# Two 16-head attentions rewritten in row tiles, by batch, with two rotating flip banks

**Trace summary.** How to read it: one execution, slowest core, us unless ns; L and a number is a source line. 1 busy time by engine, 2 the same in 40 slices (tenths; PEclk the granted TensorE clock), 3 DMA queues, 4 the chain that set the end, 5 groups by cost and what they waited for, 6 DMA issues and landing times. The chain is left out here.

```text
span 2147.1 us, 32025 instructions
## 1 busy us (share of the span) xinstructions
PE 1751.5 (82%) x10645; PEld 1178.5 (55%) x10645; DVE 1256.1 (59%) x3003; ACT 758.9 (35%) x1335; POOL 558.4 (26%) x486
## 2 busy tenths in 40 slices
PE   4899998959999799994777877688889988947980
PEld 2555555546666477772444444456666666634570
DVE  2565666546666465653888788765555666565331
ACT  1222222235555333331444444344444444411240
POOL 1343444334343011102343344110000000034205
PEclk9999999989999899997999999899999999957995
DMA  3500000000000000000000000000000000002213
GB/s 99 169 5 5 5 5 5 6 6 6 6 6 0 1 0 0 0 0 20 1 0 0 0 0 0 4 1 3 3 3 3 3 3 3 1 1 80 78 45 93
DMA packets 55216, 35.85 MB, mean 17 GB/s; under 512 B 14004, under 2 KB 50686, under 8 KB 55038
## 3 DMA queue, kind: packets, MB, share of 16 engines
q1 hardware_dynamic: 53118, 31.01, 5.2%
q0 software_dynamic: 2048, 4.20, 0.7%
HBM read 23.64 MB, written 11.55 MB: 16 GB/s over the span
## 5 line engine op out<-in xcount | busy, mean ns | idle before, releaser
L799 POOL TENSOR_TENSOR s_own<-s_kT,w_s_head_of 128x616 f32<-128x616 f32 (+1 forms) x128 | 208.8, 1644 | 274.2 <-DVE s_kT L872 116.6
L700 PE MATMUL bank<-ident,s_p 128*77 128x128 f32 (+1 forms) x1536 | 208.7, 280 | 69.1 <-ACT s_p L677 37.2
L709 ACT COPY s_pT<-bank 77x512 f32<-77x512 f32 (+1 forms) x384 | 205.4, 584 | 140.7 <-PE bank L700 140.6
L700 PEld LDWEIGHTS bank<-ident,s_p 128*77 128x77 f32 (+1 forms) x1536 | 174.6, 147 | 131.7 <-issue 62.3
L962 PE MATMUL bank<-s_own,s_qT 128*128 128x308 f32 (+1 forms) x512 | 207.1, 529 | 23.4 <-POOL s_own L799 21.3
L677 ACT ACTIVATE s_p<-s_p 128x616 f32<-128x616 f32 (+1 forms) x192 | 159.7, 832 | 139.3 <-DVE s_p L667 121.3
L135 POOL TENSOR_TENSOR s_ln_variance<-s_ln_moments,ln_eps 128x4 f32<-128x4 f32 x56 | 11.2, 200 | 725.4 <-DVE s_ln_moments L129 725.4
L1609 PEld LDWEIGHTS bank<-s_v,s_pT 77*128 77x128 f32 x1024 | 123.7, 192 | 34.4 <-issue 18.1
L654 DVE TENSOR_REDUCE s_peak<-bank 128x8 f32<-128x616 f32 x128 | 101.6, 794 | 61.2 <-PE bank L962 53.2
L1130 ACT ACTIVATE s_hT<-bank,w_s_b 128x512 f32<-128x512 f32 x128 | 87.9, 687 | 139.6 <-PE bank L1243 138.1
L1582 PE MATMUL bank<-s_vo,s_ctxT 128*77 128x512 f32 x256 | 132.1, 597 | 5.4 <-ACT s_v L1487 5.4
(11 more groups left out here) (234 smaller groups left out, 3131.8 us busy)
## 6 DMA issues: line engine op xcount, KB each, us to landing
sorted_tokens<-s_rows SPq DMA_DIRECT2D x1, 3072.0 KB, 12.9
routed_tokens<-s_xnT SPq DMA_DIRECT2D x12, 256.0 KB, 2.3
s_ctxT<-ctxT SPq DMA_DIRECT2D x16, 154.0 KB, 2.2
w_s_gateup<-s_gateup SPq DMA_DIRECT2D x1, 2048.0 KB
out<-x_all SPq DMA_DIRECT2D x8, 256.0 KB, 2.6
lam_scratch<-s_soft SPq DMA_DIRECT2D x8, 128.0 KB, 1.7
s_lam<-lam_scratch SPq DMA_DIRECT2D x64, 16.0 KB, 1.7
w_s_w1T<-s_w1T SPq DMA_DIRECT2D x1, 1024.0 KB
```

Source lines behind the costliest of these rows:

```text
L700: last = nc.tensor.transpose(self.core.bank[0:self.keys, FLIP + q % 2, j * T:(j + 1) * T], self.p[:, u % 2, 4 * (q % 2) + j, :], self.core ...
L709: self.nc.scalar.copy(self.pT[0:self.keys, u % 2, h:h + 4, :].rearrange("m h t -> m (h t)"), self.core.bank[0:self.keys, FLIP + q % 2, :]) ...
L799: nc.gpsimd.tensor_tensor(own[:, u % 2, :, :], kT[:, u // 2, :].unsqueeze(1).to_broadcast([P, HU, keys]), t["head_of"][:, h:h + HU].unsque ...
```

**Old kernel.**

| what | value |
|---|---|
| time, median of 2 runs | 2149.91 us (2148.98 to 2150.85) |
| profiled execution | 2149.33 us, span 2147.1 us |
| busy in the span: TensorE, VectorE, ScalarE, GpSimd | 1751.5, 1256.1, 758.9, 558.4 us |
| stretch of the cross attention looked at | 470 to 700 us |
| stretch of the self attention looked at | 1010 to 1370 us |
| cross attention, flips of the weighed sums (L982) and of the outputs (L988) | 18.4 us and 8.2 us for 30 batches |
| cross attention, flips of the weights (L700) and their copies (L709) | 65.0 us and 63.8 us for 30 batches |
| self attention, VectorE: bias (L661), maximum (L665) | 77.9 us x64, 78.1 us x64 |

**Task.**

```python
# stage 2: x = x + xattn(layernorm(x), ctx); 77 keys
q = (x1 @ Wq.T + bq); k = (x2 @ Wk.T + bk); v = (x2 @ Wv.T + bv)   # 16 heads of 8
scores = einsum('bhnd,bhmd->bhnm', q, k) / sqrt(8)
o = einsum('bhnm,bhmd->bhnd', softmax(scores), v)
out = o.transpose(0, 2, 1, 3).reshape(b, n, 128) @ Wo.T + bo
# stage 4: x = x + attn(layernorm(x)); 128 keys, pos_bias of [16, 128, 128]
logits = einsum('bihd,bjhd->bhij', q, k) / sqrt(8) + pos_bias
out = einsum('bhij,bjhd->bihd', softmax(logits), v).reshape(B, S, D) @ Wout.T
```

**Change tried.**

- A batch is now the unit. Its scores are four matmuls, each of 32 rows of the array (four heads) into a bank of its own; `own` holds four heads of each row tile at once.
- The weights of all 16 heads are flipped in one piece at the end of a step, in two banks that take turns among all flips and projections. In a step TensorE computes the scores of one batch, the output of the batch three back, weighs the batch two back and then flips the weights of the batch one back.
- The weighing writes the sums in place, features in partitions, by accumulating four matmuls per column tile; a second set of matmuls against ones writes the sums of the weights. The copies and flips of the weighed sums and of the outputs are gone. The reciprocal is now taken of 128x128.
- In the self attention the subtraction of the maximum is done by GpSimd.
- Scaling the normalized x and keeping q, k and v out of PSUM are done by ScalarE. The bias of v is folded into the bias of the output.
- The loops are unrolled over all batches.

```diff
-LANE = P // 4
+LANES = 4
+LANE = P // LANES
+STEP = LANE + DH
 
 
 def narrow_constants():
-
-    return (np.arange(D)[:, None] // DH == np.arange(H)[None, :]).astype(np.float32)
+    row = np.arange(P)[:, None] % LANE // DH
+    return (row == np.arange(LANES)[None, :]).astype(np.float32)
...
-        v = sbuf(s + "_v", [P, G, H, LANE])
-        weighedT = sbuf(s + "_weighedT", [P, H // 4, T])
-        inverse = sbuf(s + "_inverse", [P, 2, H])
-        o = sbuf(s + "_o", [P, 2, D])
+        own = sbuf(s + "_own", [P, 2, LANES, keys])
+        p = sbuf(s + "_p", [P, 2, H, keys])
+        peak = sbuf(s + "_peak", [P, 2, H])
+        pT = sbuf(s + "_pT", [P, 2, H, T])
+        v = sbuf(s + "_v", [P, G, LANES, LANES * STEP])
+        ones = sbuf(s + "_ones", [P, LANES * STEP])
+        inverse = sbuf(s + "_inverse", [P, T])
...
+        for user in ("xn", "k", "q"):
+            take(user, 0)
+        for step in range(BATCH + 1):
+            g = step // G + 1
+            if step % G == 3 and g < GROUPS:
+                take("k", g)
+            for part in range(2):
+                if step:
+                    take("p", step - 1, 2 * part)
+                    take("p", step - 1, 2 * part + 1)
+                if part == 0 and step % G == 3 and g < GROUPS:
+                    take("q", g)
+                if part == 0 and step % G == 1 and step < BATCH:
+                    take("v", step // G)
+            if step % G == 2 and g < GROUPS:
+                take("xn", g)
+
+        def flip_bank(*user):
+            return FLIP + place[user] % 2
...
+                def own_of(b):
+                    pool.wait_ge(drained, place["k", b // G] + 1)
+                    if b >= 2:
+                        pool.wait_ge(scored, b - 1)
+                    nc.gpsimd.tensor_tensor(own[:, b % 2, :, :],
+                                            kT[:, b % G, :].unsqueeze(1).to_broadcast([P, LANES, keys]),
+                                            t["lane_of"][:, :].unsqueeze(2).to_broadcast([P, LANES, keys]),
                                             ALU.mult).then_inc(own_ready, 1)
...
+                def lower(b):
+                    for u in range(2):
+                        pool.wait_ge(peak_ready, 2 * b + u + 1)
+                        part = p[:, b % 2, HU * u:HU * (u + 1), :]
+                        nc.gpsimd.tensor_tensor(
+                            part, part, peak[:, b % 2, HU * u:HU * (u + 1)].unsqueeze(2).to_broadcast([P, HU, keys]),
+                            ALU.subtract).then_inc(lowered, 1)
...
+                for step in range(BATCH + 1):
+                    b, g = step - 1, step // G + 1
+                    if b >= 0:
+                        exp_of(b, 0)
+                    if step % G == 3 and g < GROUPS:
+                        keep_k(g)
+                    if b >= 0:
+                        exp_of(b, 1)
+                        keep_pT(b, 0)
+                    if step % G == 3 and g < GROUPS:
+                        keep_q(g)
+                    if step % G == 1 and step < BATCH:
+                        keep_v(step // G)
+                    if b >= 0:
+                        keep_pT(b, 1)
+                    if step % G == 1 and g < GROUPS:
+                        xn_of(g)
+                    if step % G == 2 and g < GROUPS:
+                        keep_xnT(g)
...
+                def head_outputs(b):
+                    dve.wait_ge(weighed, b + 1)
+                    nc.vector.reciprocal(inverse[:, :], bank[:, SUMS, B:B + T]).then_inc(inverse_ready, 1)
+                    dve.wait_ge(inverse_ready, b + 1)
+                    if b >= 2:
+                        dve.wait_ge(out_done, b - 1)
+                    nc.vector.tensor_tensor(oT[:, b % 2, :], bank[:, SUMS, A:A + T], inverse[:, :],
                                             ALU.mult).then_inc(o_ready, 1)
...
+                for step in range(BATCH + 3):
+                    g = step // G + 1
+                    if step < BATCH:
+                        soften(step)
+                    if step >= 3:
+                        add_to_x(step - 3)
+                    if 2 <= step < BATCH + 2:
+                        head_outputs(step - 2)
+                    if step % G == 0 and g < GROUPS:
+                        moments_of(g)
...
+                def scores_of(b):
+                    pe.wait_ge(drained, place["q", b // G] + 1)
+                    pe.wait_ge(own_ready, b + 1)
+                    if b:
+                        pe.wait_ge(scores_read, 2 * b)
+                    for r in range(LANES):
+                        rows = slice(LANE * r, LANE * (r + 1))
+                        last = nc.tensor.matmul(bank[:, SCORE + r, 0:LANES * keys],
+                                                qT[rows, b % G * T:(b % G + 1) * T],
+                                                own[rows, b % 2, :, :].rearrange("p j m -> p (j m)"), start=True,
+                                                stop=True, tile_position=(LANE * r, 0))
+                    last.then_inc(scored, 1)
+
+                def flip_p(b, part):
+                    pe.wait_ge(exp_ready, 2 * b + part + 1)
+                    for q in (2 * part, 2 * part + 1):
+                        into = fill("p", b, q)
+                        for j in range(4):
+                            last = nc.tensor.transpose(bank[0:keys, into, j * T:(j + 1) * T],
+                                                       p[:, b % 2, 4 * q + j, :], core.ident[:, :])
+                        last.then_inc(filled, 1)
+
+                def weigh(b):
+
+                    pe.wait_ge(drained, max(place["p", b, 3], place["v", b // G]) + 1)
+                    pe.wait_ge(ones_ready, 1)
+                    if b:
+                        pe.wait_ge(o_ready, b)
+                    for at_column, of_lane in ((A, lambda r, j: v[0:keys, b % G, r, LANE * j:LANE * (j + 1)]),
+                                               (B, lambda r, j: ones[0:keys, LANE * j:LANE * (j + 1)])):
+                        for j in range(LANES):
+                            for r in range(LANES):
+                                last = nc.tensor.matmul(
+                                    bank[LANE * r:LANE * (r + 1), SUMS, at_column:at_column + T], of_lane(r, j),
+                                    pT[0:keys, b % 2, LANES * r + j, :], start=(j == 0), stop=(j == LANES - 1),
+                                    tile_position=(0, LANE * r))
+                    last.then_inc(weighed, 1)
...
+                for step in range(BATCH + 3):
+                    g = step // G + 1
+                    if step < BATCH:
+                        scores_of(step)
+                    if step % G == 3 and g < GROUPS:
+                        project_k(g)
+                    if step >= 3:
+                        output_of(step - 3)
+                    if 2 <= step < BATCH + 2:
+                        weigh(step - 2)
+                    if 1 <= step <= BATCH:
+                        flip_p(step - 1, 0)
+                    if step % G == 3 and g < GROUPS:
+                        project_q(g)
+                    if step % G == 1 and step < BATCH:
+                        project_v(step // G)
+                    if 1 <= step <= BATCH:
+                        flip_p(step - 1, 1)
+                    if step % G == 2 and g < GROUPS:
+                        flip_xn(g)
```

More of the change, by code:

```diff
@@ L739, in narrow_attention @@
     keys = M if cross else T
+    scale = float(DH) ** -0.5
     with ExitStack() as local:
@@ L743, in sbuf @@
             return local.enter_context(nc.sbuf_tensor(name, shape, dtype))
-        ln = Norm(core, sbuf, s + "_ln")
-        sm = Softmax(core, sbuf, s, keys, bias)
-        source = sbuf(s + "_ctxT", [P, GM]) if cross else ln.xnT
+        stats = sbuf(s + "_stats", [P, G, 6])
+        moments = sbuf(s + "_moments", [P, G, 2])
+        variance = sbuf(s + "_variance", [P, G])
+        rstd = sbuf(s + "_rstd", [P, G])
+        minus_mean = sbuf(s + "_minus_mean", [P, G])
+        shift = sbuf(s + "_shift", [P, G])
@@ L757, in narrow_attention @@
[L757 to L766, removed]
@@ new lines, in narrow_attention @@
+        cleared = sem(s + "_cleared")
+        ones_ready = sem(s + "_ones_ready")
+        bq_ready = sem(s + "_bq_ready")
+        stats_ready = sem(s + "_stats_ready")
+        moments_ready = sem(s + "_moments_ready")
+        variance_ready = sem(s + "_variance_ready")
+        rstd_ready = sem(s + "_rstd_ready")
+        shift_ready = sem(s + "_shift_ready")
+        minus_mean_ready = sem(s + "_minus_mean_ready")
+        bv_ready = sem(s + "_bv_ready")
+        bias_done = sem(s + "_bias_done")
@@ new lines, in narrow_attention @@
+        bo_ready = sem(s + "_bo_ready")
+        xn_ready = sem(s + "_xn_ready")
+        ctx_landed = sem(s + "_ctx_landed")
+        own_ready = sem(s + "_own_ready")
+        filled = sem(s + "_filled")
```

(171 more changed lines are left out.)

230 lines of the change are left out of this document (74 added, 156 removed).

**Outcome.** Faster: a run takes 8.1% less time than it did.

The kernel takes 1976.74 us, median of 2 runs (1974.62 to 1978.86), against 2149.91 us before: 0.9195 of it, 95% interval 0.9149 to 0.924. The profiled execution took 1974.62 us with a span of 1972.8 us. So 173 us are gone, all of them in the two stages that were changed. A stage is counted from ScalarE's table load at its start to ScalarE's first work of the next stage: another table load behind the cross attention, and the instruction on `w_s_gate` behind the self attention. Columns: start us, us, engine, line and operation, count, and in brackets the idle time before.

The account below looks back on a forecast made before the run. TensorE was taken to bound the cross attention, VectorE to be fuller in the self attention, with TensorE close. Savings of 25 us and 120 us, together 145, gave 2005 us, range 1965 to 2055.

Parts of the forecast that it names:

- the scores in four row tiles: TensorE, scores of a batch: if the tiles overlap, 2.5 to 0.7 us in cross attention, 4.0 to about 1.0 in self attention.
- the subtraction's move from VectorE to GpSimd: Self attention: VectorE loses 2 x 1.32 us a batch; GpSimd needs 4.1 plus 1.0 us, below TensorE and VectorE.
- the length of a self attention batch after the change: Self attention: the larger of TensorE and VectorE with some waiting, 7.4 us against 11.4 before; 120 us saved after fill and drain.
- moving the keeping and the scaling to ScalarE: Self attention, VectorE: this work leaves it, 0.7 us less a batch, towards about 7.0 us.
- The reciprocal, booked at +0.8: Self attention, VectorE: a dearer reciprocal of 128 columns, estimated at 1.0 us where 16 columns took 250 ns.
- TensorE's need: Self attention: TensorE's work a batch after the change, roughly 7.2 us, once the scores fall to about 1.0 us.
- the ones: TensorE, cross attention: matmuls against ones repeat the weighing and add 1.3 us a batch.
- The cross attention's step: Cross attention, bound by TensorE: 7.6 - 1.8 + 1.3 - 0.9 + 0.4 = 6.6 us a batch; 25 us saved after fill and drain.
- The flips in one piece: Cross attention, TensorE: two banks alternate with ScalarE's copies, about +0.4 us a batch.
- Fill and drain: Both stages: a longer pipeline start and end costs about 7 us in cross attention and 8 us in self attention.
- Waits put at nothing: Self attention: step taken as the larger engine, roughly 7.2 us, with some waiting, 7.4 us.
- The strongest way to slower: Row tiles run serially, weighing twice as dear: steps near 10.9 and 12.1 us, about 2275 us; chance of slower 0.03.

**Why the prediction was right, and where it was mis-sized.**

The forecast was 2005 us (1965 to 2055); the kernel took 1976.7 us, 173 us less than before where 145 were expected. A step below is the time of one batch in the steady part of a stage; each stage has 32 of them.

**Main cause: the scores in four row tiles.** It was expected that four matmuls of 32 rows overlap. They do: the scores of a batch fell from 2.5 to 0.80 us of TensorE in the cross attention and from 4.0 to 1.14 us in the self attention. With full rows put back into the changed kernel (which then computes sums over four heads at the same shapes), it took 2078.4 us, about 100 us more; the cross attention became 39.6 us longer and the self attention 64.9. In the cross attention this is the whole gain: with full rows the stage took 267.7 us, 264.9 before the change. With the subtraction put back as well the kernel took 2085.2 us, so the two together are about 108 of the 173 us; the rest is told below under the waits.

**The self attention needed two reliefs,** the row tiles for TensorE and the subtraction's move from VectorE to GpSimd. The step of 11.4 us was expected to fall to 7.4, with TensorE and VectorE close to each other. This held: with the subtraction put back on VectorE alone the kernel took 2020.0 us and VectorE was busy 8.44 of 8.48 us of a step. With both put back the stage took 323.3 us, with the subtraction alone moved to GpSimd 314.4, with the row tiles alone 295.5, with both 249.6. Single reliefs bring 9 and 28 us, the pair 74. GpSimd was put at 4.1 plus 1.0 us a batch, below both, and has 102.99/20 = 5.15.

**The step that was mis-sized is the length of a self attention batch after the change, 7.4 us; it is 7.05.** VectorE's work was put at 7.0 us and is 6.24: moving the keeping and the scaling to ScalarE was booked at 0.7 us a batch, but the scaling had taken 17.8 us of VectorE for 28 batches (693 ns an instruction, against 339 in the cross attention) and the three copies out of PSUM 14.4 us, together 1.15 us a batch. The reciprocal, booked at +0.8, went from 250 to 949 ns, so +0.7. That leaves 9.5 - 2.6 + 0.7 - 1.15 = 6.4; the last 0.2 us is that the records of instructions in a row overlap (54 additions of the bias, 1217 ns each, fill 63.4 us, 1.17 each). TensorE's need was put at roughly 7.2 us without a sum. The terms of the cross attention give 280.03/31.6 = 8.9, less 3.0 for the scores, plus 1.3 for the ones, less 0.9 for the flips, plus 0.4, so 6.7; its work is 6.44. The steps before were also read a little short, 11.4 for 11.58 and 7.6 for 7.81 us, since they were worked out from counts of instructions in a stretch that did not end with a group (the same 230 us give 7.6 by the count of the weighing and 7.8 by that of the scores). Steps alone make (1.25 - 1.0) x 32 = 8 and (4.54 - 4.0) x 32 = 17 us of the missing 28. Of the step of 11.58 us before, an estimated 0.3 us, 9 us in the stage, was clock: the groups at a granted clock of 1.00 took 11.3 us a batch, and after the change the stretch ran at 1.00 throughout.

**The cross attention's step, forecast at 6.6 us, is 6.56, and that is in part luck.** The row tiles were booked at 1.8 us saved a batch; with full rows put back the step grew from 6.56 to 7.70, so they save 1.14. The scores alone do take 1.45 us less than over full rows (2.25 to 0.80), but part of that had been overlapped by their neighbours. The ones were booked at 1.3 us; with them run for the first batch alone TensorE's work fell by 0.85 us a batch and the step by 0.70. These two errors nearly cancel. In the self attention that run's step fell by 0.44 us, as TensorE then waited for VectorE more. The kernel took 1945.7 us with it, so the ones cost 31 to 34 us.

**The flips in one piece.** They were booked at +0.4 us for two banks that alternate with ScalarE's copies. The single waits have that size (0.3 to 0.4 us in the timeline), but the waits of the old order went: TensorE stood idle for (93.67 - 85.46)/12 = 0.68 us a batch before and for (104.88 - 96.06)/16 = 0.55 after, so the net was no cost. With the weighing set between the two halves of the flips the kernel took 1997.1 us, part of that by falls of the clock: the first half then waits for the exponential, 1.68 us at once at the turn of a group. Weighing first gives ScalarE the time for the exponentials that the flips need.

**Fill and drain.** Set at 7 and 8 us. Stage time less 32 steps went from 15 to 18 us and from 15 to 24 us, so 3 and 9.

**Waits put at nothing without a reason:** the forecast took the self attention's step after as its larger engine and 0.2 us, though the step before stood 1.8 us above its fullest engine (11.3 us at full clock, with TensorE at 8.7 and VectorE at 9.5). The waits did shrink, to 0.6 us (7.05 against 6.44), so the sum came out, but nothing in it said why they would: that part is luck. It was not the two reliefs. Even with full rows and the subtraction on VectorE the rest of the change brought the self attention from 385.9 to 323.3 us, 62.6 of its 136.3. Its step was then 9.3 us, 0.6 above its fullest engine. Of the 2.3 us off the step an estimated 1.2 are waits (1.8 to 0.6), 0.8 are work of the fullest engine (VectorE's 9.5 before, TensorE's 8.7 in that run) and 0.3 the clock; the stage's fill and drain took 10 us of it back. Moving the outputs last in a unit of the old kernel did not bring it (2175.7 us against 2154.7), so which part of the new order shortened the waits stays open.

**The strongest way to slower.** Row tiles one after another and a weighing twice as dear did not come about: the tiles overlap, and 32 weighing instructions took 1.08 us where 16 had taken 0.64.

**What to carry to other kernels.**

When heads are narrow, look at products over all 128 rows whose operand is mostly masked to zero: here row tiles of 32 into four banks gave the same scores in a third of TensorE's time. Before taking work off one engine, write down what the next one has left for the same batch: here either relief alone gave 9 to 28 us, and both gave 74. And measure a step between two instances of the same instruction, whole groups apart, not from counts in a stretch. A step well above its fullest engine leaves room for a gain of its own, here an estimated 1.2 us a batch, though which order gets it has to be tried.

**What the runs showed of the hardware.**

- Four row tiles of 32 rows ran 2.8 to 3.2 times as fast as four full-row matmuls of the same columns: 3.6 to 1.14 us at 512 columns; at 308 columns, 34.3 us for 122/8 = 15.3 batches is 2.25 us, against 0.80. In the queue the gain was less, 2.15 and 1.14 us of TensorE's work a batch.
- The reciprocal is dear on VectorE: 949 ns for 128x128 out of PSUM, where the product of the same shape behind it took 292 ns.
- With the weighing between the flips, a wait of 1.68 us on TensorE was followed by a clock at half: 0.57 granted from 545 to 550 us and 0.50 (the lower level, 1.2 GHz) from 550 to 555 us, and 4.2 us lost in that group (31.13 against 26.95 us). A wait of the same kind and length stood in a group whose clock did not fall (at 519.01 us). Before the change the self attention ran at 0.97 in the stretch from 1010 to 1370 us, its groups taking 45.2 us at a clock of 1.00 and 47.96 at 0.93; after, it ran at 1.00 in the stretch between 990 and 1180 us.
